# The third quarter of Wx and Ww loaded between the two halves of the first tokens

### What is the reference?

```python
def ffn(x, W1, W2, W3):                      # H = 2048, D = 512
    hidden = silu(x @ W1.T) * (x @ W3.T)
    return fwht(hidden) @ W2.T

def attn(x, Wx, Ww, bw, Wk, Wv, Wr, Wout, gamma, beta):
    xn = layernorm(x, gamma, beta)
    w = sigmoid(xn @ Wx @ Ww + bw)
    k, v, r = xn @ Wk, xn @ Wv, sigmoid(xn @ Wr)
    # per head: state = (1 - w_t) * state + k_t v_t^T ; y_t = r_t state
    return y @ Wout

x = x + 0.5 * ffn(layernorm(x), W1, W2, W3)
x = x + attn(layernorm(x), Wx, Ww, bw, Wk, Wv, Wr, Wout, gamma, beta)
x = x + 0.5 * ffn(layernorm(x), W1, W2, W3)
```

### Which lines change?

The load of x's first chunk is issued in two halves with other work between them. Before, the order is: quarters 0 and 1 of Wx and Ww, both halves of the chunk, ident, quarter 2, W1 and W3 of group 0, quarter 3. After, quarter 2 stands between the halves, ahead of the second half and of ident. The second chunk's halves stay together. The work of the other engines and its order are the same.

```diff
--- before.py
+++ after.py
@@ -375,10 +375,9 @@
                 for dst, src in ((wx_sb, wxt), (ww_sb, ww)):
                     load(dst[:, k, :], src.rearrange("(k p) d -> p k d", p=P)[:, k, :], wx_loaded[k])
 
-            def load_x(c):
-                for i in range(2):
-                    cols = slice(2 * i, 2 * i + 2)
-                    load(x_chunk[c][:, cols, :], x_v[c][:, cols, :], x_loaded[2 * c + i])
+            def load_x(c, i):
+                cols = slice(2 * i, 2 * i + 2)
+                load(x_chunk[c][:, cols, :], x_v[c][:, cols, :], x_loaded[2 * c + i])
 
             def load_ups(g):
                 for m, src in enumerate((w1g, w3g)):
@@ -410,12 +409,14 @@
             load_wx(0)
             load(had_sb[:, :], had, had_loaded)
             load_wx(1)
-            load_x(0)
+            load_x(0, 0)
+            load_wx(2)
+            load_x(0, 1)
             load(ident_sb[:, :], ident, ident_loaded)
-            load_wx(2)
             load_ups(0)
             load_wx(3)
-            load_x(1)
+            load_x(1, 0)
+            load_x(1, 1)
             load_w2(0)
             load_ups(1)
             load_w2(1)
```

### Where does the old version spend its time?

How to read it: one execution, slowest core, us unless ns; L and a number is a source line. 1 busy time by engine, 2 the same in 40 slices (tenths; PEclk the granted TensorE clock), 3 DMA queues, 4 the chain that set the end, 5 groups by cost and what they waited for, 6 DMA issues and landing times.

```text
span 498.4 us, 6453 instructions; the slowest of 8 cores (496.2 to 498.4 us)
## 1 busy us (share of the span) xinstructions
PE 481.2 (97%) x2518; PEld 405.1 (81%) x2518; DVE 313.3 (63%) x490; ACT 165.2 (33%) x264; POOL 60.7 (12%) x39
## 2 busy tenths in 40 slices
PE   6999999999999999999998789999999999999997
PEld 2488888888888888888887679998788887899996
DVE  1899989862645646365556479977785106576563
ACT  1552345462122321322311322433122122755440
POOL 0000000000000000000000002024231003374640
PEclk9999999999999999999999799999999999999999
DMA  8991554609301106103230013000000023555521
GB/s 215 310 277 52 149 144 109 211 11 253 112 27 49 36 0 170 43 0 85 85 85 0 0 25 118 2 1 0 1 0 1 1 85 122 177 173 207 168 87 42
DMA packets 27405, 45.30 MB, mean 91 GB/s; under 512 B 1520, under 2 KB 16112, under 8 KB 27120
## 3 DMA queue, kind: packets, MB, share of 16 engines
q1 hardware_dynamic: 27376, 44.90, 30.4%
HBM read 39.13 MB, written 5.77 MB: 90 GB/s over the span
## 4 chain that ended last, share of the span: by engine, by line
PE 90%; DVE 4%; issue 2%; DMA 2%; SPq 1%; ACT 0%; DVEq 0%
PE mix_pj L1195 8%; PE ffn_down L532 6%; PE ffn_down L534 6%; PE ffn_down L533 6%; PE ffn_gate L508 6%; PE ffn_gate L510 6%; PE ffn_lin L510 6%; PE ffn_lin L508 6%; PE ffn_gate L509 6%; PE ffn_lin L509 6%; PE mix_row L1195 4%; PE mix_lv L1278 3%; DMA ffn_wide<-in_ww 2%; PE ffn_gate L901 2%; PE ffn_lin L903 2%
## 5 line engine op out<-in xcount | busy, mean ns | idle before, releaser
L713 DVE TENSOR_TENSOR x<-x,ffn_down 128x512 f32<-128x512 f32 x64 | 43.6, 686 | 29.4 <-PE ffn_down L534 28.8
L1195 PE MATMUL mix_pj<-xt,mix_w 128*128 128x256 f32 (+1 forms) x336 | 56.1, 320 | 0.0
L613 ACT ACTIVATE ffn_silu<-ffn_gate 128x512 f32<-128x512 f32 x32 | 19.0, 598 | 100.9 <-PE ffn_gate L510 100.9
L1195 PEld LDWEIGHTS mix_pj<-xt,mix_w 128*128 128x128 f32 x336 | 47.5, 190 | 3.9
L1179 POOL MEMSET mix_r<- 128x1024 f32 x2 | 1.8, 954 | 304.3 <-DVE x L713 304.3
L698 DVE TENSOR_TENSOR ffn_wide<-ffn_silu,ffn_lin 128x512 f32<-128x512 f32 x16 | 11.0, 686 | 31.7 <-issue 16.0
L532 PE MATMUL ffn_down<-wb,ffn_hid_hi 128*128 128x512 f32 x64 | 26.2, 410 | 4.0 <-issue 4.0
L532 PE MATMUL ffn_down<-ffn_wb,ffn_hid_hi 128*128 128x512 f32 x64 | 25.0, 391 | 1.4 <-issue 1.4
L1514 DVE TENSOR_TENSOR mix_r<-mix_r,mix_decay 64x256 f32<-64x256 f32 x32 | 18.4, 576 | 12.1 <-PE mix_lv L1278 11.4
L533 PE MATMUL ffn_down<-wb,ffn_hid_hi 128*128 128x512 f32 x64 | 25.9, 405 | 0.0
L534 PE MATMUL ffn_down<-wb,ffn_hid_lo 128*128 128x512 f32 x64 | 25.9, 404 | 0.0
(11 more groups left out here) (194 smaller groups left out, 1189.2 us busy)
## 6 DMA issues: line engine op xcount, KB each, us to landing
raw<-in_w1g SPq DMA_DIRECT2D x16, 512.0 KB, 5.2
raw<-in_w3g SPq DMA_DIRECT2D x16, 512.0 KB, 6.7
raw<-w2p SPq DMA_DIRECT2D x14, 512.0 KB, 6.7
ffn_fly<-in_w2t SPq DMA_DIRECT2D x4, 1024.0 KB, 10.1
w2p<-ffn_flown_out SPq DMA_DIRECT2D x8, 384.0 KB, 4.3
x<-in_x SPq DMA_DIRECT2D x4, 512.0 KB, 10.5
ffn_wide<-in_wxt SPq DMA_DIRECT2D x4, 256.0 KB, 6.5
ffn_wide<-in_ww SPq DMA_DIRECT2D x4, 256.0 KB, 7.7
```

What stands on the lines that cost most here:

```text
L613: nc.scalar.activation(silu[:, h, :], gate[h][:, :], ACT.Silu).then_inc(silu_done, 1)
L713: nc.vector.tensor_tensor(tile, tile, down[t][:, :], ALU.add).then_inc(added, 1)
L1195: last = nc.tensor.matmul(psum, lhs[a][:, kk, lcols], rhs[e][:, kk, rcols], start=(i == 0), stop=(i == len(steps) - 1))
```

### What were the times without the change?

| | before |
|---|---|
| times of three runs | 499.84, 520.88, 521.47 us (median 520.88) |
| the profiled execution's own time | 500.38 us |
| its span, slowest core | 498.4 us (cores: 496.2 to 498.4) |
| TensorE matmul busy | 481.2 us (97%) |
| VectorE busy | 313.3 us (63%) |
| ScalarE busy | 165.2 us (33%) |
| chain that ended last | TensorE 90%, VectorE 4%, DMA 2% |

### What was expected?

TensorE, fed by one load queue in fixed order and 97% busy, was taken as the bound. Removing 1.17 us of waiting against spent normalization slack gave -1.0 to +0.8 us, so no change: 521.0 us, range 499 to 523.

### Faster or slower?

New time over old: 1.046, so slower.

| | before | changed |
|---|---|---|
| median of six runs | 520.64 us | 522.16 us |
| lowest to highest | 499.62 to 521.47 us | 521.57 to 565.48 us |
| ratio (95% interval) | | 1.046 (1.041 to 1.051) |
| profiled execution, own time | 500.38 us | 522.85 us |
| its slowest core's span | 498.4 us | 520.8 us |

The ratio can't be read as the cost of the change. It sets two runs of before, 499.62 and 499.84 us, against runs of the changed kernel in which four cores, two on each die, had been given a lower TensorE clock; the medians of all six runs, in which most runs of both kernels have such a core, differ by 0.3%.

What follows compares the result with a forecast made beforehand.

Steps and rivals of the forecast that it cites:

- forecast of no change: Whole kernel: 521.0 us, range 499 to 523, with less than 1 us expected from the change itself.
- the sum: Start of the kernel up to the gate: removed wait and later transposes together give -1.0 to +0.8 us, most likely near zero.
- within 2%: Whole kernel: the changed time stays within 2% of before, chance 0.95; faster by over 2% 0.02, slower 0.03.
- Quarter 2 in time: TensorE's products of quarter 2: its load lands near 13.3 us, before it is wanted, removing 1.17 us of waiting.
- The slack of the normalization: Before the transposes: 2.6 us of slack absorbs x's later second half; transposes start at 17.8 to 19.6 us, against 18.76.
- The slow way that was named: Ahead of the transposes: TensorE, idle some 2 us, falls to the lower clock level for several us, giving about 525 us.

### Why the prediction missed the measured outcome

**The main cause.** The measured 4.6% is a TensorE clock of 0.81 that some pairs of cores are given for some 160 us in some executions. Such a core, called slowed here, takes about 519 us, any other 497, in either kernel. The ratio compares two runs of the kernel before without such a core (499.62 and 499.84 us, of six runs) with runs of the changed kernel, which had slowed cores in every run. In a later timing the changed kernel took 500.27 to 500.91 us in eight of thirteen runs, and the ratio was 1.0012 (1.0002 to 1.0022). So between cores that are not slowed the change costs 0.7 us (497.62 against 496.97; 0.4 to 0.8 us from chip to chip), and not 22. What it may do to the number of slowed cores is a question of its own, taken up below.

**The step that failed** was the forecast of no change from a time that has two levels 21 us apart. The prediction said 521.0 us, no change, and less than 1 us from the change itself. The last holds between unslowed cores; but I took the 499.84 to 521.47 us of before for a width around the sum, gave 0.95 to "within 2%", and had no term for which level the comparison would be made at. The profile of before, 500.38 us, showed one level alone; the two other times of before, 520.88 and 521.47, could have told of the second. The median, 522.16 us, lies inside the forecast range of 499 to 523 and within 0.3% of that of before, but this is luck: it needed slowed cores in most runs of both kernels. The comparison that counts is of other runs and gave 4.6%.

**Does the order of the loads bring the clock down?** Not shown, and not excluded; the counts lean to yes. Against it: the kernel before was slowed in each of 25 runs on one chip and in 3 of 36 on two others, so that the chip or the hour weighs far more than the kernel. For it: in four comparisons out of five the changed kernel had more runs with a slowed core (7 of 7 against 4 of 6, 6 of 6 against 6 of 11, 5 of 13 against 2 of 17, with zeros 3 of 10 against 1 of 10), and fewer only in one (12 of 13 against 25 of 25). Counted by pairs of cores it had the larger share in all four timings with cores on record, most clearly in one, 16 of 24 against 10 of 44. That leans to the change making the slow clock more frequent, but it is a count and not a cause.

As for TensorE's wait ahead of the transposes as the cause, three things speak against it: with the wait filled by extra products 59% of the core pairs were slowed, against 56% with the wait; with the wait stretched to over 4 us, 5 of 24 pairs on a chip where the kernel before had 10 of 44; and in the kernel before a pair of cores fell to 0.81 at about 12 us, with TensorE busy on both without a break since the first product. One thing speaks for it: on the chip where the kernel before was slowed in every run, a wait of over 4 us came with all 40 core executions slowed instead of about half. The wait does go with when the slow stretch begins. With it, 12 of 16 slowed cores in traces fell at 25 to 26 us; without it, in the kernel before and with the wait filled, none of 10 did, but at 12 to 15 or 125 to 127 us (two traces only). What the order of the loads does to the frequency, if it does something, stays open.

**Quarter 2 in time: right, and worth less.** The step said that the third quarter of Wx and Ww (quarter 2) would land before TensorE wants it, which removes 1.17 us. In the changed kernel quarters 0 to 2 run in one row, from 5.04 to 18.68 on core 5; no wait for Ww is left there, nor on any core of four traces. But 1.17 us is the wait of one core. Over the eight cores of the kernel before it was 0.23 to 1.19 us, 0.72 on the mean.

**The slack of the normalization: right in kind, short in size.** The step said that the second half of x would land at 13.3 to 15.0 and the transposes start between 17.8 and 19.6, and took zero as the likeliest sum. VectorE took up that half at 13.82 to 14.25 us on the mean of the cores of four traces, and the transposes started at 18.57 to 18.99, against 18.08 in the trace of before. The landing lay in the middle of the range and so did the start. What was mis-sized is the reference: I compared with 18.76, which is core 1, the latest of the eight (18.60 by the timeline, from which the means are taken); their mean of 18.08 already makes the same landing a loss. Up to the gate it is 23.43 to 24.05 against 22.87, +0.6 to +1.2 us, and the span keeps 0.65 of it, inside the -1.0 to +0.8 of the sum but not close to zero.

**The slow way that was named: it exists, on few cores and smaller.** It was a fall to the lower clock level for several us behind a wait of some 2 us, to end at about 525 us. In four traces of the changed kernel 3 of 32 cores did fall, and none in the traces of the kernel before. The windows of two cores of one execution, first core 0, then core 1:

```profile
17.50:20.00 2.50, 1.09 (x7) 0.70 (x7) 2.29 (x9) 1.06 (x2) 0.00 (x0) 1.00 0.99 358
20.00:22.50 2.50, 2.50 (x16) 1.77 (x15) 2.50 (x5) 2.39 (x5) 0.00 (x0) 1.00 0.99 291
...
17.50:20.00 2.50, 0.68 (x5) 0.71 (x6) 2.29 (x9) 1.06 (x1) 0.00 (x0) 0.93 1.03 277
20.00:22.50 2.50, 2.50 (x14) 2.50 (x13) 2.50 (x5) 1.80 (x3) 0.00 (x0) 0.50 1.04 343
```

Both start the transposes at 19.3, after waits of 1.4 and 2.0 us. Core 1 works at 0.50, which is 1.2 GHz, from 20 to about 23 us. By the chains of the two cores the gate begins at 24.70 and at 26.37:

```profile
21.27 3.43 PE ffn_down L470 x8
24.70 0.23 PE ffn_gate L509
...
22.66 3.71 PE ffn_down L470 x8
26.37 0.23 PE ffn_gate L509
```

That is 1.67 us, and since the slowest of eight cores counts, one such core is enough. It is a part of why the changed kernel is 0.8 to 1.0 us slower by the slowest core. With the second half of x moved another 1 MB back in the queue the fall came every time: all 16 cores of two traces fell to 0.50, and cores without the 0.81 stretch took 503.5 us.

### What carries over to other kernels?

Moving a load up in a single queue moves another back. Ask which chain has slack on every core, not on the one of the page: here the page showed the latest core, with nearly the longest wait, and the others had less to gain. And where times come in two levels, find out first which one a comparison stands on; cores of one execution with the same program and different granted clocks show it in one look, and the mean over unslowed cores settles 0.1% where the slowest core's time jumps by 4%. Then count the slowed cores as well, against the kernel before on the same chip: a change that costs 0.1% on a core could still cost more by how often cores are slowed.

### What did the runs show of the hardware?

A granted clock of 0.81, between the two levels of 1.2 and 2.4 GHz, came in stretches of some 160 us on pairs of cores (0 and 1, 2 and 3, 4 and 5, 6 and 7), on one die or on both. In the longest runs some cores had it nearly throughout (561.0 to 563.5 us in the run of 565.48). It began at 12 to 15, 25 to 31 or 125 to 127 us and ended while TensorE was still busy: core 5 was back at 0.98 by 185 to 190 us with PE busy for all of the 5.00 us. At 0.81 the same kinds of matmuls took 1.154 times as long.

The Trainium skill, page "TensorE: Matmul & The Clock Gate", section "Seeing it yourself", describes a peak-current limiter that gives a die 13/16 of the clock (1.95 GHz) once three of its cores run dense matmuls, for as long as the load lasts, and not with operands that are all zero. The 0.81 agrees with 13/16. Three points do not fit these runs: single pairs of cores were slowed while the other pair of the die was not, the stretch ended under full load, and 18 of 19 runs of the kernel before on one chip had none of it though all eight cores were busy. Its word on operands that are all zero no run here tests: with zeros for the transposed tokens, but not for the weights or for the work of the first 20 us, 3 of 10 runs of the changed kernel still had slowed cores.

Waits of 1.96, 1.97 and 3.30 us ahead of the transposes were followed by a fall to 0.50, waits of 2.34, 2.63, 2.75 and 3.07 us on other cores were not (the last with zeros for the tokens, which changes nothing ahead of the transposes): the length of the wait alone did not decide.
